# Cross-attention of a two-layer kernel rewritten per half of a pair of key tiles, with 32 rows per head and the maximum brought in by a second turn

## Chip, cores and metric

The kernel runs on one core of one Trainium2 chip. The metric is device time in microseconds (us), the median of several executions. TensorE is called PE, VectorE DVE, ScalarE ACT, GpSimd POOL, SyncE SP. A load of PE's stationary operand is a record of its own (PEld).

## The reference

Layer 0 is attention of x (8 batches, 256 queries, 128 features) over a context of 1601 tokens with 16 heads of 64. Layer 1 is a block of self-attention (causal), cross-attention over the same context, and an MLP. Only the cross-attention is touched. It has 16 heads of 8:

```
h = _ln(x, ln2_g, ln2_b)
q = (h @ ca_wq + ca_bq) * 8 ** -0.5 ; k = y @ ca_wk + ca_bk ; v = y @ ca_wv + ca_bv
q, k = rope(q), rope(k)                         # per head of 8
s = einsum('blhd,bmhd->bhlm', q, k)             # 256 queries x 1601 keys
a = einsum('bhlm,bmhd->blhd', softmax(s), v)
x = x + (a @ ca_wo + ca_bo)
```

## The kernel before

The program runs layer 0, self-attention, cross-attention and the MLP one after the other, each a block of its own. The rotated keys and the values of the cross-attention were made beside layer 0 and lie in DRAM (`kv_scratch`).

Cross-attention is `layer1_attention` with `causal` False. After a norm and the query projection (`normed_projection`), it goes through 32 tasks: 8 batches times 4 groups of 4 heads (HG). A step of the loop works on three tasks at once: it does the scores, exp and value products of task s, finds the maxima of task s+2, and prepares keys and queries of task s+3.

The score products are exact to about float32 with float32r operands: each head has a high and a low part of q and k. Four heads share the 128 rows of the array. In `ksrc` the 128 rows are four blocks of 32 (the 8 features of the 4 heads): k high, k high, k low, and a block of ones. In `qsrc` they are q high, q low, q high, and a block for minus the maximum. PE turns both through pX (L1127, L1131). ACT copies the turned keys to `KX` (L1309, mostly in two copies of 256 columns). The turned queries are multiplied by a mask per head on their way to `QX` (two heads on ACT, L1300, two on DVE, L1407), so that a product of one head meets zeros in the other heads' rows.

- Maxima: 32 items a task (4 heads, 2 tiles of queries, 4 chunks of 402 keys). PE makes 128 x 402 scores in one of two banks `mb` (L1161), DVE reduces them to `mxc` (L1375). After the last, DVE takes minus the maximum (L1379), PE turns it (L1147, a 33rd item), and DVE spreads it into the last rows of `QX` (L1365).
- Scores, keys on the partitions: per key tile of 128 (13 of them, the last 65) two products of 512 columns (L1178) into `st[kt % 2]`; ACT takes exp of 128 x 1024 to `pT`, a ring of four (L1335).
- Values: per key tile four products (each two records) of 32 columns and 256 queries into four parts of pO (L1193). After 13 tiles ACT copies pO to `OT` (L1345), PE turns it (L1282), DVE divides (L1413, L1416). Once a batch two more turns and the output product follow (L1222, L1228) and DVE adds to xs (L1391).

The order on each engine is the order of the program: `places` sets at which key tile the items stand, singly, among scores and values; `ktask` sets where the keys and queries of task s+3 are turned, `kcopy` where ACT copies them. PE waits for `ex` (exp of tile kt) before the scores of tile kt+2 and the values of tile kt. Two of the step's waits are those for `c_red` (a bank of the maxima is free) and `s_mm` (scores are there for exp).

`steps` writes step 0, the steps 29 to 31 out; the 28 between are a loop over the batches, `eng.Fori(0, B - 1)`, of four steps each. The maxima of tasks 0 and 1 come ahead of step 0, over the four banks of `st`.

Of the kernel before, what the change touches and what calls it, by code (L numbers as in the profile page):

```python
# [14 lines left out]
F32 = mybir.dt.float32  # L15
F32R = mybir.dt.float32r
BF16 = mybir.dt.bfloat16
ALU = mybir.AluOpType
ACT = mybir.ActivationFunctionType
AX = mybir.AxisListType  # L20
ds = bass.ds

P = 128
B, LQ, D = 8, 256, 128
LK = 1601
QT = LQ // P
KT = (LK + P - 1) // P
LAST = LK - (KT - 1) * P
NCH = 4
CH = (LK + NCH - 1) // NCH  # L30
CH += CH % 2
CSTART = [min(c * CH, LK - CH) for c in range(NCH)]
# [3 lines left out]
TG = 4  # L36
# [3 lines left out]
H1, HD1 = 16, 8  # L40
KVG = [list(range(t, min(t + 2, KT))) for t in range(0, KT, 2)]
HG = 4
G1 = H1 // HG
R = HG * HD1
# [7 lines left out]
def row_everywhere(row):  # L52

    return row.rearrange("(o n) -> o n", o=1).broadcast_to([P, row.shape[0]])
# [672 lines left out]
def normed_projection(nc, ctx, name, xs, g, beta, w, b, rope, identf, q_hi, q_lo, kv_all, turn_banks, out_banks, eps=1e-5):  # L727
# [4 lines left out]
    NT = B * QT  # L732
    n = len(w)

    def sb(nm, shape, dt=F32):
        return ctx.enter_context(nc.sbuf_tensor(f"{name}_{nm}", shape, dt))

    def sem(nm):
        return ctx.enter_context(nc.semaphore(f"{name}_{nm}"))
# [7 lines left out]
    xh = sb("xh", [P, NT * D])  # L747
    hT = sb("hT", [P, NT * D])
    qs = sb("qs", [P, NT * D])
    rot = sb("rot", [P, NT * D])  # L750
    rotk = sb("rotk", [P, NT * D]) if n > 1 else None
    w_in, st, ag, sd, rs, xn = sem("w_in"), sem("st"), sem("ag"), sem("sd"), sem("rs"), sem("xn")
    t_mm, t_ev, p_mm, p_ev = sem("t_mm"), sem("t_ev"), sem("p_mm"), sem("p_ev")
    r1, r2, r3, q_ready, k1, k2, k_ready = sem("r1"), sem("r2"), sem("r3"), sem("q_ready"), sem("k1"), sem("k2"), sem("k_ready")
# [106 lines left out]
def layer1_attention(nc, name, xs, norm, w, b, q_hi, q_lo, kv_all, kv_dram, wo, bo, nkt, last_w, causal, consts, identf, identb, maskq, maskk):  # L861
# [20 lines left out]
    with ExitStack() as ctx:  # L882
# [3 lines left out]
        def sem(nm):  # L886
# [24 lines left out]

        (project_load, project_vector, project_gpsimd, project_scalar, project_turns, project_products), (
            q_ready, k_ready, projected) = normed_projection(
                nc, ctx, name, xs, *norm, w, b, consts["rope"], identf, q_hi, q_lo, kv_all,
                [st[0][:, 0:512], st[0][:, 512:1024], st[1][:, 0:512], st[1][:, 512:1024]], [mb[0], mb[1], pO])
# [506 lines left out]
            steps(dve, step)  # L1422


def mlp(nc, xs, g, beta, w1, b1, w2, b2, identf, out, eps=1e-5):

    NT = B * QT
# [4 lines left out]
    with ExitStack() as ctx:  # L1432
        def sb(nm, shape, dt=F32):
            return ctx.enter_context(nc.sbuf_tensor(f"mlp_{nm}", shape, dt))

        def sem(nm):
            return ctx.enter_context(nc.semaphore(f"mlp_{nm}"))
# [6 lines left out]
        xh, hT = sb("xh", [P, NT * D]), sb("hT", [P, NT * D])  # L1444
        act_out = sb("gelu", [P, 2, NF, 512])
        banks = [ctx.enter_context(nc.psum_tensor(f"mlp_bank{i}", [P, 512], F32)) for i in range(8)]
        c_in, st, ag, sd, rs, xn = sem("c_in"), sem("st"), sem("ag"), sem("sd"), sem("rs"), sem("xn")
        t_mm, t_ev, f_mm, gl, y_mm, y_ev, stored = (sem("t_mm"), sem("t_ev"), sem("f_mm"), sem("gl"), sem("y_mm"),
                                                    sem("y_ev"), sem("stored"))
        biased = sem("biased")  # L1450
        block = ctx.enter_context(nc.Block())
# [88 lines left out]
def build(nc, x, ctx_in, w, consts, out):  # L1540

    kv_dram = nc.dram_tensor("kv_scratch", (B, P, KT * 2 * D), F32).ap()

    def w1(name):
        return w["L1_xattn_" + name]

    with ExitStack() as ctx:
        def sb(name, shape, dt=F32):
            return ctx.enter_context(nc.sbuf_tensor(name, shape, dt))

        xs = sb("xs", [P, B * QT * D])
        identf = sb("identf", [P, P])
        identb, maskq, maskk = sb("identb", [P, P], BF16), sb("maskq", [P, QT * LQ], BF16), sb("maskk", [P, P], BF16)
        with ExitStack() as layer0:
            xnT = layer0.enter_context(nc.sbuf_tensor("xnT", [P, B * LQ], F32))
            M = layer0.enter_context(nc.sbuf_tensor("M", [P, H0 * D], F32))
            layer0_attention(nc, (x, w["L0_xattn_norm_w"], w["L0_xattn_wq"], w["L0_xattn_wk"], consts["ident"],
                                  consts["mask_q"], consts["mask_k"], xs, xnT, M, identf, identb, maskq, maskk),
                             ctx_in, w["L0_xattn_wv"], w["L0_xattn_wo"], w1("ca_wk"), w1("ca_wv"), w1("ca_bk"),
                             w1("ca_bv"), consts["cos_k"], consts["sin_k"], kv_dram, xs, xnT, M, identf)  # L1560
        q_hi, q_lo = sb("q_hi", [P, B * QT * D], F32R), sb("q_lo", [P, B * QT * D], F32R)
        with ExitStack() as self_attention:
            kv_all = self_attention.enter_context(nc.sbuf_tensor("kv_all", [P, B * QT, 2 * D], F32))
            layer1_attention(nc, "sa", xs, (w1("ln1_g"), w1("ln1_b")), [w1("sa_wq"), w1("sa_wk"), w1("sa_wv")],
                             [w1("sa_bq"), w1("sa_bk"), w1("sa_bv")], q_hi, q_lo, kv_all, None, w1("sa_wo"), w1("sa_bo"),
                             QT, P, True, consts, identf, identb, maskq, maskk)
        layer1_attention(nc, "ca", xs, (w1("ln2_g"), w1("ln2_b")), [w1("ca_wq")], [w1("ca_bq")], q_hi, q_lo, None, kv_dram,
                         w1("ca_wo"), w1("ca_bo"), KT, LAST, False, consts, identf, identb, maskq, maskk)
        mlp(nc, xs, w1("ln3_g"), w1("ln3_b"), w1("fc1_w"), w1("fc1_b"), w1("fc2_w"), w1("fc2_b"), identf, out)


# [37 lines left out]
```

## Time and profile before

| what | us |
|---|---|
| median of 3 runs | 2970.8 (2966.46 to 2970.93) |
| span of the profiled execution | 2971.3 |
| cross-attention, from its first load to the last addition | 2043.7 to 2928.4 |
| first exp of step 0 | 2108.3 |
| busy time of PE in the span | 2821.5 (95%) |
| busy time of DVE, ACT, POOL | 2008.0, 1687.3, 329.2 |

The profiled execution's own time is its span, 2971.3, which lies 0.5 above the median. Matmuls are pipelined and their ends are modelled: for what a product costs, the distance from its start to the start of the next one is read, not its duration. Neighbouring instructions of one kind are merged in a timeline row (x8 is eight of them), and [0.37 <-PE ...] tells how long the engine had stood idle before it and on what.

### The profile page before, as it was taken

To read this page: it belongs to the slowest core of one execution; us is meant where nothing else is said; L and a number is where in the kernel's file an instruction comes from. 1 tells how busy PE (TensorE), PEld (TensorE's weight loads), DVE (VectorE), ACT (ScalarE), POOL (GpSimd) and SP (SyncE) were. 2 spreads that over 40 slices of the span, in tenths; PEclk is the share of its full clock that TensorE was granted. 3 is DMA by queue.
4 is the path that set the end of the run, shared out by engine and by line. 5 is a ranking of instruction groups with operands and counts; after the bars stand their busy time and mean duration, and the time that the engine had idled before them with its cause. 6 is when DMAs were issued, how large, how long until landed. Compare 5 with 4: busy or idle time off the path is not lost. (4 is left out here: it accounts for less than half of the span.)

```text
span 2971.3 us, 60230 instructions
## 1 busy us (share of the span) xinstructions
PE 2821.5 (95%) x20328; PEld 2090.1 (70%) x20328; DVE 2008.0 (68%) x4113; ACT 1687.3 (57%) x4020; POOL 329.2 (11%) x488
## 2 busy tenths in 40 slices
PE   7999999999999999999999994996999999999998
PEld 6888888888888887888888883664555555555554
DVE  5666665666665665666666667777887877788772
ACT  4555655565555555555555552664465656566565
POOL 1101002002002002002002004222111111011100
PEclk9999999999999999999999997998999999999999
DMA  2010000100100100100100000001000000000000
GB/s 73 10 33 6 28 15 5 39 4 5 39 4 5 39 4 7 39 4 6 39 4 8 27 0 15 1 0 34 24 24 2 23 24 1 24 24 23 2 1 23
DMA packets 34769, 51.03 MB, mean 17 GB/s; under 512 B 4200, under 2 KB 31216, under 8 KB 32624
## 3 DMA queue, kind: packets, MB, share of 16 engines
q1 hardware_dynamic: 34672, 49.61, 5.1%
q8 instruction: 77, 1.26, 0.2%
q14 instruction: 20, 0.16, 0.0%
HBM read 26.53 MB, written 14.68 MB: 14 GB/s over the span
## 5 line engine op out<-in xcount | busy, mean ns | idle before, releaser
L636 DVE TENSOR_REDUCE mx<-S 128x1 f32<-128x402 f32 x1024 | 572.5, 572 | 409.6 <-PE S L348 407.5
L532 ACT ACTIVATE prob<-S,negm 128x402 f32<-128x402 f32 (+1 forms) x1024 | 604.6, 594 | 249.2 <-DVE negm L639 247.8
L1375 DVE TENSOR_REDUCE ca_mxc<-ca_mb 128x1 f32<-128x402 f32 x960 | 539.4, 574 | 167.4 <-PE ca_mb L1161 137.7
L439 PE MATMUL tb<-identf,prob 128*128 128x128 f32 (+1 forms) x3328 | 503.4, 274 | 4.8 <-ACT prob L532 4.8
L439 PEld LDWEIGHTS tb<-identf,prob 128*128 128x128 f32 (+1 forms) x3328 | 407.7, 140 | 83.4 <-issue 24.2
L1335 ACT ACTIVATE ca_pT<-ca_st 128x1024 f32<-128x1024 f32 (+1 forms) x416 | 421.6, 1034 | 75.6 <-PE ca_st L1178 75.3
L346 PE MATMUL S<-cTh,qh 128*128 128x402 f32 x1024 | 427.9, 418 | 10.6 <-ACT prob L532 6.6
L540 ACT COPY pT<-tb 128x512 f32<-128x512 f32 (+1 forms) x512 | 215.5, 421 | 380.0 <-PE tb L439 380.0
L645 DVE COPY pT<-tb 128x512 f32<-128x512 f32 x512 | 349.1, 682 | 112.1 <-PE tb L439 112.1
L372 PE MATMUL pO<-pT,V 128*64 128x256 f32 (+1 forms) x3328 | 399.7, 385 | 0.0
L1161 PE MATMUL ca_mb<-ca_KX,ca_QX 128*128 128x402 f32 x960 | 377.5, 409 | 20.4 <-issue 17.8
L348 PE MATMUL S<-cTl,qh 128*128 128x402 f32 x1024 | 356.3, 348 | 0.0
L347 PE MATMUL S<-cTh,ql 128*128 128x402 f32 x1024 | 354.9, 347 | 0.0
L1161 PEld LDWEIGHTS ca_mb<-ca_KX,ca_QX 128*128 128x128 f32 x960 | 181.0, 190 | 208.6 <-issue 130.2
L372 PEld LDWEIGHTS pO<-pT,V 128*64 128x64 f32 (+1 forms) x3328 | 222.6, 137 | 132.2 <-issue 38.0
L1178 PE MATMUL ca_st<-ca_QX,ca_KX 128*128 128x512 f32 (+1 forms) x832 | 272.4, 409 | 2.8 <-DVE ca_mxc L1375 1.6
L1193 PE MATMUL ca_pO<-ca_pT,ca_V 128*32 128x256 f32 (+1 forms) x3328 | 268.9, 396 | 0.1
L346 PEld LDWEIGHTS S<-cTh,qh 128*128 128x128 f32 x1024 | 194.4, 190 | 55.0 <-issue 21.5
L363 PE MATMUL pX<-wv_sb,cT 128*128 (+3 forms) x1664 | 227.3, 275 | 0.0
L311 POOL TENSOR_TENSOR kv<-kv,bkv 128x3328 f32<-128x3328 f32 x8 | 58.4, 7303 | 1474.0 <-ACT kv L569 1474.0
L363 PEld LDWEIGHTS pX<-wv_sb,cT 128*128 128x128 f32 (+1 forms) x1664 | 203.7, 188 | 0.8
L532 ACT ACTIVATION_READ_ACCUMULATOR prob<-S,negm 128x1 f32 x1024 | 203.2, 198 | 0.0
(224 smaller groups left out, 3202.8 us busy)
## 6 DMA issues: line engine op xcount, KB each, us to landing
kv_scratch<-kv SPq DMA_DIRECT2D x8, 1664.0 KB, 6.7
ca_kvb<-kv_scratch SPq DMA_DIRECT2D x8, 1664.0 KB, 6.9
Mr<-M SPq DMA_DIRECT2D x64, 128.0 KB, 2.0
ctx_tok<-in_ctx SPq DMA_DIRECT2D x8, 768.0 KB
out<-xs SPq DMA_DIRECT2D x4, 256.0 KB, 2.3
wq_sb<-in_L_xattn_wq SPq DMA_DIRECT2D x1, 512.0 KB, 3.8
wk_sb<-in_L_xattn_wk SPq DMA_DIRECT2D x1, 512.0 KB, 4.6
wv_sb<-in_L_xattn_wv SPq DMA_DIRECT2D x1, 512.0 KB, 5.1
```

Source lines behind the costliest of these rows:

```text
L346: nc.tensor.matmul(S[:, c, 0:CH], qh[:, slot, h, q], cTh[:, k], start=True, stop=False)
L347: nc.tensor.matmul(S[:, c, 0:CH], ql[:, slot, h, q], cTh[:, k], start=False, stop=False)
L348: nc.tensor.matmul(S[:, c, 0:CH], qh[:, slot, h, q], cTl[:, k], start=False, stop=True).then_inc(s_mm, 1)
L363: last = nc.tensor.matmul(pX[0:w, i * P:(i + 1) * P], cT[:, kt * P:kt * P + w], wv_sb[:, ds(p * P, P)], start=True, stop=True)
L372: last = nc.tensor.matmul(pO[h * HD0:(h + 1) * HD0, 0:LQ], V[0:w, prev, kt, h * HD0:(h + 1) * HD0], pT[prev][h][0:w, kt, :], start=kt == 0 ...
L439: last = nc.tensor.transpose(tb[g % 2][0:w, i * P:(i + 1) * P], prob[:, k % 2, kt * P:kt * P + w], identf[:])
L532: nc.scalar.activation(prob[:, k % 2, c * CH:c * CH + CH - lo], S[:, c, lo:CH], ACT.Exp, bias=negm[:, k % 2:k % 2 + 1], accum_out=dens[:, ...
L636: nc.vector.reduce_max(mx4[:, k % 2, c:c + 1], S[:, c, 0:CH], AX.X).then_inc(mx_c, 1)
L645: nc.vector.tensor_copy(pT[slot][h][:, GROUPS[g][0]:GROUPS[g][-1] + 1, qt * P:(qt + 1) * P], tb[g % 2][:].rearrange("p (n q) -> p n q", n= ...
L1161: last = nc.tensor.matmul(bank[:, 0:CH], QX[:, HG * g + j, qt * P:(qt + 1) * P], KX[:, g, CSTART[c]:CSTART[c] + CH], start=True, stop=True)
L1335: nc.scalar.activation(pT[0:w, i % RING, 0:n], st[i % 2][0:w, 0:n], ACT.Exp).then_inc(ex, 1)
L1375: nc.vector.reduce_max(mxc[:, g % 2, qt, j, c:c + 1], bank[:, 0:CH], AX.X).then_inc(c_red, 1)
```

## The change

Cross-attention gets a function of its own, `cross_attention`. What differs:

- A head has 32 rows of its own: one for minus the maximum (ones in the keys), 8 each for the three products of parts, and 7 zeros. Four heads are again 128 rows. No masks: after a turn ACT copies the 32 rows of each head into their place in a buffer whose other rows were zeroed once (`QM` for the maxima, `QS` for the scores; four copies each).
- The maximum: DVE writes minus the maximum straight into the first column of each head in `qsrc`, and the queries are turned a second time (unit "S"), into `QS`. The 33rd item and the DVE operations on `QX` are gone.
- Two key tiles form a pair (7 pairs a step, the last with one tile). `st[hp]` holds the scores of two heads (hp 0 or 1) for both tiles; exp is over 1024 columns of it. PE waits for exp of half hp before it makes half hp of the next pair, and the 16 value products of a pair stand together, behind the second half's scores.
- Items stand as 2, 2 and 1 in a pair, two in the last one: `ITEMS_AT`.
- Keys are prepared for 8 heads (two tasks) at a time, in two slots; V and the kv load are doubled as well.
- ACT copies turned keys 512 columns at a time, one group in each of the third to sixth pairs, between the two exps; the four copies of "S" stand there in the second pair, those of "Q" after the last.
- All users of pX form one written order, `PX_ORDER`, each waiting for the one before it.
- All steps are written out, -3 to 31, with constant waits: no loop. Steps -2 and -1 do the maxima of tasks 0 and 1 over the two banks `mb`.
- `normed_projection` uses the buffer of `xh` for `rot` as well.

```diff
@@ normed_projection @@
-    rot = sb("rot", [P, NT * D])
+    rot = xh
@@ new: cross_attention @@
+    ITEMS_AT = [(2, 2, 1)] * 6 + [(2, 0, 0)]
...
+        ksrc = sb("ksrc", [P, 2, KT, 2 * HG, 32])
+        qsrc = sb("qsrc", [P, 2, QT, H1, 32])
+        V = sb("V", [P, 2, KT, 2 * HG, 32])
+        KX = sb("KX", [P, G1, KT * P], F32R)
+        QM = sb("QM", [P, 2, HG, LQ], F32R)
+        QS = sb("QS", [P, 2, HG, LQ], F32R)
+        pT = sb("pT", [P, 2, 2, 1024])
...
+            for q in (QM, QS):
+                nc.gpsimd.memset(q[:].bitcast(F32), 0.0).then_inc(clear, 1)
+            nc.gpsimd.memset(ksrc[:, 0], 0.0).then_inc(blank, 1)
...
+            def values_in(hb):
+                bb, hf, slot = hb // 2, hb % 2, hb % 2
+                if hb >= 2:
+                    pool.wait_ge(pv, (2 * (hb - 2) + 2) * KP)
...
+            for hb in range(2, 2 * B):
+                keys(hb)
+                if hb % 2 == 0:
+                    queries(hb // 2)
+                values_in(hb)
...
+            def max_items(t, items):
+                for m in items:
+                    qt, c, j = m // (NCH * HG), m // HG % NCH, m % HG
+                    at = t * NI + m
...
+                    if at >= 2:
+                        pe.wait_ge(m_red, at - 1)
+                    nc.tensor.matmul(mb[m % 2][:, 0:CH], QM[:, t % 2, j, qt * P:(qt + 1) * P],
+                                     KX[:, t % G1, CSTART[c]:CSTART[c] + CH], start=True, stop=True).then_inc(m_mm, 1)
+            def key_scores(t, kp, hp):
+                at = half(t, kp, hp)
...
+                if at >= 2:
+                    pe.wait_ge(ex, at - 1)
+                for kk in range(2):
+                    kt = 2 * kp + kk
...
+                    last = nc.tensor.matmul(st[hp][0:wd, kk * 512:(kk + 1) * 512], KX[:, t % G1, kt * P:kt * P + wd],
+                                            QS[:, t % 2, 2 * hp:2 * hp + 2, :].rearrange("p j q -> p (j q)"), start=True, stop=True)
+                last.then_inc(st_mm, 1)
...
+            for s in range(-3, TASKS):
+                live = s >= 0
+                closes = s >= 1 and (s - 1) % G1 == G1 - 1
...
+                for kp in range(KP):
+                    nt, nk = (s, kp + 1) if kp + 1 < KP else (s + 1, 0)
+                    max_items(s + 2, items_of(kp, 0))
+                    if kp == 1 and closes:
+                        turn_output(s - 1)
+                    if kp == 2 and closes:
+                        project_output(s - 1)
+                    if live:
+                        key_scores(nt, nk, 0)
+                    if kp == 0 and s >= 1:
+                        turn_values(s - 1)
+                    max_items(s + 2, items_of(kp, 1))
+                    if live:
+                        key_scores(nt, nk, 1)
+                        values(s, kp)
+                    max_items(s + 2, items_of(kp, 2))
+                    if kp == 0:
+                        turn_queries(s + 1, "S")
+                    if 1 <= kp <= 4:
+                        turn_keys(s + 3, kp - 1)
+                    if kp == 5:
+                        turn_queries(s + 3, "Q")
...
+            def shifted_copy(t):
+                act.wait_ge(x_mm, PX_AT["S", t] + 1)
+                for j in range(HG):
+                    rows = slice(32 * j, 32 * j + 32)
+                    last = nc.scalar.copy(QS[rows, t % 2, j, :], pX[rows, 0:LQ])
+                last.then_inc(x_act, 1)
...
+            for s in range(-3, TASKS):
+                for kp in range(KP):
+                    probabilities(s, kp, 0)
+                    if kp == 0 and s >= 1:
+                        values_copy(s - 1)
+                    if kp == 1:
+                        shifted_copy(s + 1)
+                    if 2 <= kp <= 5:
+                        keys_copy(s + 3, kp - 2)
+                    probabilities(s, kp, 1)
+                    if kp == 1 and s >= 1 and (s - 1) % G1 == G1 - 1:
+                        output_copy(s - 1)
+                queries_copy(s + 3)
```

## Rows read from the trace of the kernel before

**Rows 1.** The page, its first line.

```profile
span 2971.3 us, 60230 instructions
```

**Rows 2.** View by windows: busy us (count) of each engine, PE's granted clock, DMA.

```profile
2091.00:2108.00 17.00, 15.03 (x47) 9.24 (x47) 16.54 (x33) 3.54 (x8) 5.47 (x12) 0.80 0.03 7
2108.00:2136.00 28.00, 27.43 (x182) 14.87 (x181) 18.73 (x33) 15.70 (x24) 2.60 (x6) 0.88 0.15 58
2136.00:2160.00 24.00, 23.93 (x180) 13.09 (x178) 19.59 (x38) 15.02 (x22) 2.66 (x5) 1.00 0.00 1
```

**Rows 3.** ACT's timeline, the copy of pO that ends each step: start, duration.

```profile
2135.56 0.37 ACT L1345 COPY ca_OT<-ca_pO 128x256 f32<-128x256 f32 x1 [1.97 <-PE ca_pO L1193]
...
2236.23 0.37 ACT L1345 COPY ca_OT<-ca_pO 128x256 f32<-128x256 f32 x1 [1.95 <-PE ca_pO L1193]
2266.61 0.37 ACT L1345 COPY ca_OT<-ca_pO 128x256 f32<-128x256 f32 x1 [1.97 <-PE ca_pO L1193]
...
2367.69 0.37 ACT L1345 COPY ca_OT<-ca_pO 128x256 f32<-128x256 f32 x1 [1.98 <-PE ca_pO L1193]
...
2867.61 0.37 ACT L1345 COPY ca_OT<-ca_pO 128x256 f32<-128x256 f32 x1 [1.97 <-PE ca_pO L1193]
```

**Rows 4.** Waits: total us, times, longest; whole span, then from 2867.

```profile
PE ca_mb L1161 <- issue: 17.8, 4, 4.8
...
PEld ca_pO L1193 <- issue: 12.0, 37, 0.4
```

**Rows 5.** PE's timeline inside a step, and in the written-out tail.

```profile
2505.58 0.63 PE L1161 MATMUL ca_mb<-ca_KX,ca_QX 128*128 128x402 f32 x2
...
2506.70 0.45 PE L1161 MATMUL ca_mb<-ca_KX,ca_QX 128*128 128x402 f32 x1
...
2507.94 0.60 PE L1131 MATMUL ca_pX<-identf,ca_ksrc 128*128 128x128 f32 x4
2508.29 0.43 PE L1161 MATMUL ca_mb<-ca_KX,ca_QX 128*128 128x402 f32 x1
...
2509.88 0.45 PE L1161 MATMUL ca_mb<-ca_KX,ca_QX 128*128 128x402 f32 x1
2510.16 0.63 PE L1178 MATMUL ca_st<-ca_QX,ca_KX 128*128 128x512 f32 x2
2510.63 0.35 PE L1161 MATMUL ca_mb<-ca_KX,ca_QX 128*128 128x402 f32 x1
...
2511.47 0.45 PE L1161 MATMUL ca_mb<-ca_KX,ca_QX 128*128 128x402 f32 x1
...
2906.77 0.73 PE L1178 MATMUL ca_st<-ca_QX,ca_KX 128*128 128x512 f32 x2
2907.43 1.07 PE L1193 MATMUL ca_pO<-ca_pT,ca_V 128*32 128x256 f32 x16
2908.43 0.73 PE L1178 MATMUL ca_st<-ca_QX,ca_KX 128*128 128x512 f32 x2
```

**Rows 6.** ACT's timeline: copies of turned keys and queries, and an exp.

```profile
2062.40 0.58 ACT L1309 CAST ca_KX<-ca_pX 128x512 fp32r<-128x512 f32 x1 [0.75 <-PE ca_pX L1131]
...
2066.81 1.57 ACT L1300 ACTIVATE ca_QX<-ca_pX,ca_hmask 128x256 fp32r<-128x256 f32 x4 [3.25 <-PE ca_pX L1127]
...
2508.57 0.37 ACT L1309 CAST ca_KX<-ca_pX 128x256 fp32r<-128x256 f32 x1 [1.80 <-PE ca_pX L1131]
2508.84 1.03 ACT L1335 ACTIVATE ca_pT<-ca_st 128x1024 f32<-128x1024 f32 x1
```

**Rows 7.** DVE's timeline: maxima in the prologue and in a step.

```profile
2074.57 15.69 DVE L1375 TENSOR_REDUCE ca_mxc<-ca_st 128x1 f32<-128x402 f32 x32
...
2506.07 1.69 DVE L1375 TENSOR_REDUCE ca_mxc<-ca_mb 128x1 f32<-128x402 f32 x3 [0.37 <-PE ca_mb L1161]
```

**Rows 8.** POOL's timeline in the prologue.

```profile
2061.83 2.07 POOL L1048 COPY ca_qsrc<-q_hi 128x64 f32<-128x64 f32 x2 [3.94 <-DVE q_lo L811]
...
2088.73 4.38 POOL L1035 MEMSET ca_V<- 128x1248 f32 x4
```

More of the change, by code:

```diff
@@ L1566, in build @@
                              QT, P, True, consts, identf, identb, maskq, maskk)
-        layer1_attention(nc, "ca", xs, (w1("ln2_g"), w1("ln2_b")), [w1("ca_wq")], [w1("ca_bq")], q_hi, q_lo, None, kv_dram,
-                         w1("ca_wo"), w1("ca_bo"), KT, LAST, False, consts, identf, identb, maskq, maskk)
+        cross_attention(nc, xs, (w1("ln2_g"), w1("ln2_b")), [w1("ca_wq")], [w1("ca_bq")], q_hi, q_lo, kv_dram,
+                        w1("ca_wo"), w1("ca_bo"), consts, identf)
         mlp(nc, xs, w1("ln3_g"), w1("ln3_b"), w1("fc1_w"), w1("fc1_b"), w1("fc2_w"), w1("fc2_b"), identf, out)
```

286 lines of the change are left out of this document (added).

## The prediction

> **What bounds the kernel now.** I began with the page, for the span: 2971.3 us [rows 1]. The median of the runs is 2970.8 us, so the profiled execution stands 0.5 us above it, and what lies around the span is taken as unchanged; the sum starts from 2971.3. The edit touches only cross-attention, which starts at 2043 and hands over at 2928, so next I read that part. The view by windows shows three stages [rows 2]: a prologue with VectorE (DVE) busy 16.54 of 17.00 us and TensorE (PE) waiting at a granted clock of 0.80, a first step at 0.88, then steps at 1.00 in which PE is busy for 23.93 of 24.00 us. Then I read ScalarE's (ACT's) timeline for the copy of pO, which comes once a step [rows 3]. Between 2266.61 and 2367.69 there are four steps, 25.27 us each (three of about 24.7 and one of 26.6 that also carries the output of a batch). Between 2135.56 and 2867.61 there are 28 steps in 732.05 us. At 25.27 they would be 707.6, so 24.5 us are something else. The list of waits names it [rows 4]: PE stood still four times, up to 4.8 us, waiting for nothing but its own instructions. The step from 2236.23 to 2266.61 (30.38 us) has one. These places are where the loop over batches jumps back; two of its six jumps show none.
>
> Last comes PE's timeline inside a step, for what each piece costs when nothing holds it [rows 5]. A maximum product ("item") 0.28 (2509.88 to 2510.16); the two score products of a key tile 0.47 (to 2510.63); an item and the eight value products 0.84 (to 2511.47), so 0.57 for the block. That is 1.60 per key tile with two items, thus 20.8 for 13 tiles. A third item adds 0.29 at six tiles (1.7), the bias turn 0.14, the key turns 0.35 for each group of four (2507.94 to 2508.29), 1.1 with the short one, query and output turns 0.3. Sum 24.05 against 24.7 measured: PE's own work sets the step, and about 0.7 are waits for DVE. Such a wait is seen at 2506.70: two items left from 2505.58 on, and the next use of the first one's bank came 1.12 later. DVE's row [rows 7] divides this: the maximum starts 0.49 after the product, lasts 0.57, and the bank is free about 0.06 after. Before, items stand mostly singly with other work between them, so this is rarely paid.
>
> **The change, part by part.** PE's count of products does not change: 32 items, 26 score products, 52 value products a step, two turns of queries in place of two of the maximum. The zeros beside a head are streamed as the masked zeros were, at the same width. Two PE terms move:
> - Value products of two key tiles stand together. Sixteen in a row took 1.00 (2907.43 to 2908.43) [rows 5] against 2 x 0.57; six pairs save 0.8.
> - The bias turn (0.14) becomes the second query turn (0.15, an estimate from the same length of turn): 0.
>
> Unhindered, a full pair of key tiles costs: items a and b 0.51 (0.28 and, as each score product of 0.47/2, 0.23 behind another), scores 0.47, items c and d 0.51, scores 0.47, values 1.00, item e 0.29, key turns 0.35 = 3.60. Without its turns it is 3.25: five such, the sixth with half the scores (2.78), the seventh with two items, four scores and one block of values (2.0), and 1.6 of turns give 22.7 a step, 1.35 less than before's 24.05. If that were all, it would be faster.
>
> Two waits are added, both in each pair.
> *Banks of the maxima.* e goes 0.64 before a (key turns between). Its maximum runs from -0.15 to 0.42, so b, which reuses e's bank, leaves at 0.48 and not 0.24. b's maximum starts at 0.97 and ends at 1.54; d needs that bank: it leaves at 1.60 and not 1.46. Together 0.38, so the pair takes 3.98. Queued behind d on PE are the second scores and all values.
> *ACT's order.* ACT does exp of half 0, then the copy of turned keys, then exp of half 1, and PE's second scores and the values wait for the latter. The keys were turned at the end of the pair before (-0.35). From turn to copy 0.63 (2507.94 to 2508.57) [rows 5, 6], copy of 512 wide 0.58 less 0.10 overlap [rows 6], exp 1.04, release 0.05: the second scores can leave at 1.85, where the bank rule puts them at 1.91. The two limits coincide; with weights that are no longer loaded ahead I take 4.07 for such a pair.
> In the second pair ACT has four copies of 32 rows in that place. A copy of 256 wide lets the next instruction start 0.27 later (2508.57 to 2508.84) [rows 6]; four are 1.08; with 0.45 from turn (-0.19) to copy and exp, scores leave at 2.4 instead of 2.0 and expose their weights (0.66 and not 0.47, as at 2906.77 [rows 5]): 2.4 + 0.66 + 1.00 + 0.29 + 0.35 = 4.7. The upper bound for a copy is the masked one, four in 1.57 [rows 6]: +0.5.
> The step: first pair 3.84 (it has no e before it), second 4.7, third and fourth 4.07 each, fifth 3.79 (short key group), sixth 3.95 (one score product per half, but e close before b), last 2.42. Sum 26.8. Every fourth step carries the output, whose turn now waits for the four copies before it in pX and whose projection waits for the key copy: +0.6, so 0.15 on average. 27.0 against 25.27: **+1.73 for each of 30 steps, +52.**
>
> DVE loses the bias row (1.2) and two heads of queries (0.7) a step; it is not last in any wait but the banks', so this is costed at nothing, under PE's 3.6 per pair; without that cover nothing would be lost either, as it only shrinks. POOL (GpSimd) is busy 2.66 of 24.00 us [rows 2], and twice that would still leave it idle. In its queue one thing stands behind another: values_in waits for the values of two tasks before, and the next keys stand behind it, still a step (27 us) early. SP issues the kv loads one batch ahead, never waited for after the first. Sharing `rot` with `xh` adds no wait: the turns that read xh precede the projections that DVE has already waited for. Cost 0 in both attention stages.
>
> **Loops gone.** The steps are written out, so PE never jumps back: **-24.5** [rows 3, 4]. The Trainium skill ("Runtime: NRT & Kernel Launch", instruction fetch mechanics) says fetching ahead is sequential and a taken branch outside the window stalls. By it all six jumps might pay, 6 x 5.1 = 31 by the 30.38 row; the trace has four, and I keep 24.5.
>
> **Prologue.** Before, four banks fed DVE, 32 maxima in 15.69 us, 0.49 each [rows 7]. After, items of tasks 0 and 1 use two banks, 1.12 per two: 0.56 each, 64 x 0.07 = +4.5. POOL first clears two query buffers and a key buffer. 4.38 us for four of 1248 wide [rows 8] gives 1.8 + 1.8 + 2.9 us, before the kv load lands; but the copies into query slots then meet DVE's long operations, where a 64-wide copy takes 1 to 2 us [rows 8], and I put the first item 2 us later than DVE is free. **+7**, bounds 0 and 15 (at 0.80 clock each product is longer by up to 0.17).
>
> **Tail.** Two steps without items were scores plus values per tile; sixteen at once saves 0.14 a pair, and exp at 1.0 per half is then nearly the bound, about **-3**.
>
> Sum: 2971.3 + 52 - 24.5 + 7 - 3 = **3003**.
>
> **Rivals.**
> *The waits do not appear* (faster). If e, b and d never meet (DVE's start closer to the product than 0.49) and ACT's copies slip under PE's values, a step is 22.7 + 0.15, the waits of 0.7 as before and 0.7 in the second pair: 24.25, 30 x -1.02 = -31; with -24.5, +7, -3: 2920. It decides from a step under 25.95, which is 3.1 of waits where the forecast has 4.2. For it: before, waits for DVE were only 0.7 in a plain step. Against: the 1.12 is seen on the two-bank scheme, and the ACT chain alone gives 0.63 + 0.48 + 1.04 + 0.05 + 0.47 + 1.00 + 0.29 = 3.96 a pair with a key copy. 0.22.
> *The clock falls.* More small pauses on PE may lower the granted clock. The first step (2108 to the copy at 2135.56), at 0.88, took 27.6 against 24.7 at 1.00 [rows 2, 3]; +2.9 on 30 steps: 3003 + 87 = 3090. For it: 0.80 in the prologue, where each item waited for DVE. Against: steps with 0.4 us pauses stayed at 1.00. 0.12. The Trainium skill ("TensorE: Matmul & The Clock Gate", a second failure mode) says that PE idling briefly between groups while it cycles through PSUM banks makes the clock swing; the prologue agrees with it, 0.80, the steady steps with pauses of half a microsecond do not, 1.00.
> *Straight code starves.* If each step waited once for its instructions as at the jump: 5.1 x 32 = 163, 3166. The last three steps are already written out, and from 2867 on PE's longest wait for issue is 0.4 [rows 4]: 0.03.
> *No change that can be told*, waits of 3.1 a step, between the two: 0.05.
>
> **How the numbers follow.** Forecast 0.58, own range 2980 to 3030 (0.7 a step each way). About 0.2% (6 us) is what this measurement can tell. Faster 0.22, same 0.05, slower 0.73. The range for 8 in 10 takes in part of the faster rival and most of the clock: 2935 to 3080.
>
> **What would show it.** Distance of the pO copies near 27.0 (forecast), 24.3 (rival); no wait of PE for issue near 5 us; in a pair, item d 1.1 after b; second scores right behind the exp that follows the key copy; value blocks of sixteen at 1.00; clock 1.00. It is wrong if DVE starts sooner after a product than 0.49, if ACT's copies overlap better, or if the clock drops.

## The result, and the profile after

The changed kernel takes 3046.15 us (median of 4 runs, 3039.29 to 3047.69) against 2968.63 (4 runs on the same chip, 2961.01 to 2970.93): a ratio of 1.0252, 95% interval 1.023 to 1.0275. It is slower, as forecast, and inside the wide range of 2935 to 3080, but outside the forecast's own 2980 to 3030: the move is 75 us between the two profiled executions and 78 between the medians, where 32 was forecast.

The page's first line (against [rows 1]): the span is 3045.9, 74.6 over the 2971.3 of before.

```profile
span 3045.9 us, 57031 instructions
```

ACT's copy of pO (now L1761) ends each step, as in [rows 3]. The first, and the one that ends the last step with full work:

```profile
2156.49 0.37 ACT L1761 COPY ca_OT<-ca_pO 128x256 f32<-128x256 f32 x1
...
2962.62 0.37 ACT L1761 COPY ca_OT<-ca_pO 128x256 f32<-128x256 f32 x1
```

These copies cut the 74.6 into four parts; "before" is read from the same copies of the old kernel.

| stretch | before | after | difference | forecast |
|---|---|---|---|---|
| to the first pO copy | 2135.56 | 2156.49 | +20.9 | +7 + 1.73 = +8.7 |
| 29 steps | 756.18 | 806.13 | +49.95 | 29 x 1.73 - 24.5 = +25.7 |
| last two steps | 33.07 | 33.80 | +0.7 | -3 |
| after the last copy | 46.49 | 49.48 | +3.0 | 0 |

The forecast's 30 steps are step 0, which lies in the first stretch, and the 29 of the second. So the steps missed by 24.2, the first stretch by 12.2 and the end by 6.7: 43.1 in all, the distance from 3045.9 to 3002.8, which is the forecast before it was rounded. A plain step is now 27.73 and one with a batch's output 28.05 (27.81 on average over four); none is longer than 28.07, while before four of six jumps back had cost 5.5 to 7.4 us.

The executions do not all reach cross-attention at the same time. Self-attention's last addition on DVE starts at 2042.95 before and at 2044.38 after:

```profile
2044.38 0.42 DVE L1391 TENSOR_TENSOR xs<-xs,sa_st 128x256 f32<-128x256 f32 x1 [2.10 <-PE sa_st L1228]
```

So 1.4 of the 20.9 are there before cross-attention begins. Ahead of that addition only the buffer `rot` differs between the two kernels, and with one and the same code the new kernel's runs below take 251.2 to 253.1 for self-attention, against 251.4 before; whether the shared buffer has a part in the 1.4 is not shown. Counted from that addition, the first maximum starts 36.4 later and not 31.6 (+4.8). From it to the first exp of step 0 are 47.3 and not 33.8 (+13.5), and from there to the first pO copy 28.4 and not 27.2 (+1.2).

The windows (columns as in [rows 2]): the prologue in two parts, and a step.

```profile
2075.00:2100.00 25.00, 16.31 (x39) 9.80 (x39) 19.78 (x29) 1.97 (x4) 10.96 (x10) 0.50 0.19 68
2100.00:2128.00 28.00, 24.82 (x59) 14.78 (x60) 21.23 (x40) 6.33 (x16) 3.72 (x6) 0.50 0.00 0
2156.00:2184.00 28.00, 26.02 (x189) 14.37 (x181) 17.79 (x36) 17.88 (x28) 0.00 (x0) 1.00 0.00 1
```

In the steps the granted clock is 1.00, as before. From 2075 to 2128, which holds all maxima of the prologue, it is 0.50, PE's lower level of 1.2 GHz, where before it was 0.80.

The waits from 2200 to 2900 (total us, times, longest), against [rows 4]:

```profile
PEld ca_mb L1622 <- DVE ca_mxc L1797: 122.6, 321, 0.6
PEld ca_mb L1622 <- issue: 70.0, 170, 0.4
...
PEld ca_st L1638 <- ACT ca_pT L1730: 16.5, 19, 0.9
```

No wait for issue is longer than 0.4, so straight code does not starve. The new waits are those forecast: item products wait for a bank of the maxima, score products for exp.

PE's timeline of the second pair of a step (items a to a, 2299.07 to 2304.25) and of the third (2304.25 to 2308.41), against [rows 5]:

```profile
2299.07 0.43 PE L1622 MATMUL ca_mb<-ca_KX,ca_QM 128*128 128x402 f32 x1
2299.76 0.45 PE L1622 MATMUL ca_mb<-ca_KX,ca_QM 128*128 128x402 f32 x1 [0.27 <-DVE ca_mxc L1797]
2300.05 0.63 PE L1638 MATMUL ca_st<-ca_QS,ca_KX 128*128 128x512 f32 x2
2300.52 0.81 PE L1622 MATMUL ca_mb<-ca_KX,ca_QM 128*128 128x402 f32 x2
2301.94 0.73 PE L1638 MATMUL ca_st<-ca_QS,ca_KX 128*128 128x512 f32 x2 [0.61 <-ACT ca_pT L1730]
2302.60 1.07 PE L1655 MATMUL ca_pO<-ca_pT,ca_V 128*32 128x256 f32 x16
2303.60 0.45 PE L1622 MATMUL ca_mb<-ca_KX,ca_QM 128*128 128x402 f32 x1
2303.89 0.60 PE L1593 MATMUL ca_pX<-identf,ca_ksrc 128*128 128x128 f32 x4
2304.25 0.93 PE L1622 MATMUL ca_mb<-ca_KX,ca_QM 128*128 128x402 f32 x2
2305.01 0.63 PE L1638 MATMUL ca_st<-ca_QS,ca_KX 128*128 128x512 f32 x2
2305.48 0.81 PE L1622 MATMUL ca_mb<-ca_KX,ca_QM 128*128 128x402 f32 x2
2306.13 0.70 PE L1638 MATMUL ca_st<-ca_QS,ca_KX 128*128 128x512 f32 x2
2306.76 1.07 PE L1655 MATMUL ca_pO<-ca_pT,ca_V 128*32 128x256 f32 x16
2307.76 0.46 PE L1622 MATMUL ca_mb<-ca_KX,ca_QM 128*128 128x402 f32 x1
...
2308.41 0.42 PE L1622 MATMUL ca_mb<-ca_KX,ca_QM 128*128 128x402 f32 x1
```

ACT's timeline beside it, against [rows 6]:

```profile
2299.35 1.49 ACT L1754 CAST ca_QS<-ca_pX 32x256 fp32r<-32x256 f32 x4 [1.80 <-PE ca_pX L1608]
2300.86 1.94 ACT L1730 ACTIVATE ca_pT<-ca_st 128x1024 f32<-128x1024 f32 x2
2304.53 0.59 ACT L1737 CAST ca_KX<-ca_pX 128x512 fp32r<-128x512 f32 x1 [1.72 <-PE ca_pX L1593]
2305.01 1.95 ACT L1730 ACTIVATE ca_pT<-ca_st 128x1024 f32<-128x1024 f32 x2
```

The third pair can be walked along the ring: item e at 2303.60, turn 0.29 later, copy 0.64 after that, exp 0.48 after the copy's start (2305.01), second scores 1.12 after exp's start (2306.13), values 0.63 later because their weights were not loaded ahead, item e again 1.00 later. That is 4.16. In the second pair the copy of 0.48 is replaced by four of 32 rows that last 1.49 together: exp starts at 2300.86 and not 2299.83, and PE waits 0.61 for it. From item a to item a the pair takes 5.18.

DVE at the start of the prologue, against [rows 7], and PE beside it:

```profile
2080.83 1.06 DVE L1797 TENSOR_REDUCE ca_mxc<-ca_mb 128x1 f32<-128x402 f32 x2
2082.20 1.06 DVE L1797 TENSOR_REDUCE ca_mxc<-ca_mb 128x1 f32<-128x402 f32 x2 [0.31 <-PE ca_mb L1622]
```

```profile
2082.83 1.19 PE L1622 MATMUL ca_mb<-ca_KX,ca_QM 128*128 128x402 f32 x2 [0.19 <-DVE ca_mxc L1797]
```

Two maxima every 1.37 us, thus 0.69 for one where four banks had given 0.49. The first starts 6.3 later than before (2074.57), 1.4 of it from the later arrival.

### The profile page after: what moved, and what is told of

Read it like the earlier page. It is cut to its first block and busy times, and to the rows that moved or that the text cites. A ratio compares the mean times of both kernels' runs of the same rounds, so it can differ in the third digit from the quotient of the medians.

```text
span 3045.9 us, 57031 instructions
## 1 busy us (share of the span) xinstructions
PE 2852.4 (94%) x20328; PEld 2116.7 (69%) x20328; DVE 1941.7 (64%) x4052; ACT 1752.0 (58%) x4151; POOL 323.9 (11%) x393
## 5 line engine op out<-in xcount | busy, mean ns | idle before, releaser
L1797 DVE TENSOR_REDUCE ca_mxc<-ca_mb 128x1 f32<-128x402 f32 x1024 | 553.6, 574 | 306.3 <-PE ca_mb L1622 288.2
L1622 PE MATMUL ca_mb<-ca_KX,ca_QM 128*128 128x402 f32 x1024 | 433.9, 442 | 56.9 <-DVE ca_mxc L1797 46.7
L439 PEld LDWEIGHTS tb<-identf,prob 128*128 128x128 f32 (+1 forms) x3328 | 407.6, 140 | 83.4 <-issue 24.2
L645 DVE COPY pT<-tb 128x512 f32<-128x512 f32 x512 | 349.5, 683 | 112.1 <-PE tb L439 112.1
L1622 PEld LDWEIGHTS ca_mb<-ca_KX,ca_QM 128*128 128x128 f32 x1024 | 195.3, 194 | 278.2 <-DVE ca_mxc L1797 176.5
L1638 PE MATMUL ca_st<-ca_QS,ca_KX 128*128 128x512 f32 (+1 forms) x832 | 272.3, 410 | 17.3 <-ACT ca_pT L1730 17.1
L1655 PE MATMUL ca_pO<-ca_pT,ca_V 128*32 128x256 f32 (+1 forms) x3328 | 226.7, 387 | 0.0
```

The costliest lines, as they stand in the source:

```text
L439: last = nc.tensor.transpose(tb[g % 2][0:w, i * P:(i + 1) * P], prob[:, k % 2, kt * P:kt * P + w], identf[:])
L645: nc.vector.tensor_copy(pT[slot][h][:, GROUPS[g][0]:GROUPS[g][-1] + 1, qt * P:(qt + 1) * P], tb[g % 2][:].rearrange("p (n q) -> p n q", n= ...
L1622: nc.tensor.matmul(mb[m % 2][:, 0:CH], QM[:, t % 2, j, qt * P:(qt + 1) * P], KX[:, t % G1, CSTART[c]:CSTART[c] + CH], start=True, stop=Tru ...
L1797: nc.vector.reduce_max(mxc[:, t % 2, qt, j, c:c + 1], mb[m % 2][:, 0:CH], AX.X).then_inc(m_red, 1)
```

## Experiments

Each ratio is to runs of before on the same chip, so differences of medians carry the chips' differences as well. The other columns are read from each kernel's trace. The fourth is the start of self-attention's last addition. Up to there after and e2 to e9 have the same code, and yet it moves from 2039.6 to 2044.4. So the first pO copy is counted from it.

| kernel | us | ratio to before, 95% interval | last addition | from it to first pO copy | plain / output step |
|---|---|---|---|---|---|
| before | 2968.6 | 1 | 2042.95 | 92.6 | 24.72 / 26.57, and jumps |
| after | 3046.2 | 1.0252 (1.023 to 1.0275) | 2044.38 | 112.1 | 27.73 / 28.05 |
| e1 before, steps written out | 2942.0 | 0.9917 (0.9886 to 0.9948) | 2038.30 | 92.7 | 24.82 / 26.44 |
| e2 four banks in the prologue | 3027.2 | 1.0207 (1.0175 to 1.0238) | 2042.06 | 97.4 | 27.70 / 28.03 |
| e3 items and scores alternate | 3059.0 | 1.0307 (1.0274 to 1.0339) | 2042.10 | 112.9 | 28.10 / 28.98 |
| e4 copies behind the second exp | 3013.6 | 1.0159 (1.0128 to 1.019) | 2040.78 | 110.7 | 26.63 / 27.87 |
| e5 e3 and e4 | 2986.1 | 1.0068 (1.0045 to 1.009) | 2041.77 | 109.7 | 25.37 / 28.02 |
| e6 four copies of the same rows | 3028.6 | 1.0212 (1.0177 to 1.0247) | 2041.94 | 111.3 | 27.25 / 27.70 |
| e7 e5 and e2 | 2972.5 | 1.0023 (1.0008 to 1.0038) | 2041.94 | 94.9 | 25.38 / 28.01 |
| e8 earlier start | 3042.7 | 1.0255 (1.0232 to 1.0279) | 2039.64 | 111.1 | 27.71 / 28.05 |
| e9 e7, e8, and copies moved back | 2973.6 | 1.0018 (1.0004 to 1.0031) | 2043.08 | 96.6 | 25.37 / 28.01 |

**e1: the old kernel without its loop.** The function serves self-attention as well, whose loop is written out with it.

```diff
-            with eng.Fori(0, B - 1) as b:
+            for b in range(B - 1):
```

> The kernel before with its 28 looped steps of cross-attention written out and nothing else changed (self-attention too, as both use the same steps). Theory: the four waits of PE for its own code, 24.5 us with what follows them, vanish: 2944 us against 2969 (0.9917), and the copies of pO stand 24.7 apart, 26.6 where a batch closes. Rival, straight code must be fetched as well and pays the same elsewhere: 2969 within 6.

It took 29 us less than before on the same chip (2970.98), and is the fastest kernel of this study. In the trace cross-attention's 29 steps take 730.29 against 756.18: -25.9, where the prediction put -24.5. The last addition of self-attention stands 4.65 sooner as well, but only 1.2 of that lie in self-attention, whose loop is gone too (250.2 from DVE's first instruction in it to that addition, against 251.4); the other 3.5 lie ahead of it, in layer 0, whose code is the same. The longest wait of PE for its own instructions is gone from the list for PE's products, whose largest entry from 2131 to 2900 is now

```profile
PE ca_pX L1222 <- DVE ca_A L1416: 6.1, 8, 0.8
```

So the term of the jumps was right, and with it the price of the rewrite itself is larger than the two kernels' difference: 3046 against 2942, of which the 1.2 in self-attention are no part of the rewrite. That four of six jumps paid, and not all, holds too: against 24.84 for the same step in e1, the six steps behind a jump had taken 5.5, 0.2, 6.1, 7.4, 0.2 and 6.8 more. The Trainium skill ("Runtime: NRT & Kernel Launch", instruction fetch mechanics) has a taken branch stall only where its target is outside the window already fetched; the four dear jumps agree with it, and what let two be cheap no run here shows.

**e2: four banks for the first maxima.** The items of tasks 0 and 1 take the four halves of `st` in turn, as before the change.

```diff
-                    if at >= 2:
-                        pe.wait_ge(m_red, at - 1)
-                    nc.tensor.matmul(mb[m % 2][:, 0:CH], ...
+                    ahead = 4 if t < 2 else 2
+                    if at >= ahead:
+                        pe.wait_ge(m_red, at - ahead + 1)
+                    nc.tensor.matmul(item_bank(t, m)[:, 0:CH], ...
...
                 if s == 0:
+                    pe.wait_ge(m_red, 2 * NI)
```

> The changed kernel, with the maxima of tasks 0 and 1 over the four banks of st instead of the two of mb. Theory: two banks at half clock set the prologue (two items in 1.37 us); with four DVE takes one in 0.49, so 64 items last 33 us instead of 47, and the time falls by 13 us to 3033. Rival, the late start and the half clock set it and not the banks: at most 3 us less.

The medians differ by 19 us and the ratios by 13, where 13 were expected. In the trace the way from self-attention's last addition to the first pO copy is 14.7 shorter (97.4 against 112.1). From the first maximum to the first exp are 32.2 and not 47.3, though PE now also waits for all maxima before the first scores, which go into the same banks. DVE no longer pauses between maxima, and the clock is higher:

```profile
2078.09 8.46 DVE L1804 TENSOR_REDUCE ca_mxc<-ca_st 128x1 f32<-128x402 f32 x17
```

```profile
2075.00:2100.00 25.00, 19.97 (x67) 12.70 (x68) 24.88 (x47) 5.46 (x13) 12.04 (x14) 0.77 0.19 68
2100.00:2125.00 25.00, 22.16 (x117) 12.62 (x115) 17.57 (x36) 11.62 (x19) 0.00 (x0) 0.93 0.00 1
```

17 maxima in 8.46 are 0.50 each. The second window reaches into step 0. The prologue's 0.69 came from having two banks. That a product at the lower clock frees its bank later, and so makes the pauses longer, fits the 0.69 against the 0.56 read in a step, but was not tried by itself.

**e3: items and score products alternate.** Item b moves between the two score products of the first half, d between those of the second.

```diff
-                    max_items(s + 2, items_of(kp, 0))
+                    max_items(s + 2, i0[:1])
...
-                        key_scores(nt, nk, 0)
+                        key_scores(nt, nk, 0, (s + 2, i0[1:]))
```

> The changed kernel, with items b and d of each pair between the two score products of their half instead of behind a and c. Banks never make PE wait long. Theory, bank rule and ACT's order coincide in the pairs with a key copy: those stay at 4.1 us, only the first, sixth and last pair gain, together about 1.2 us a step: 3012 us. Rival, the banks alone hold the pair: it falls to 3.7 in all pairs, 3 us a step: 2955.

It went the other way, 13 us slower by the medians, where both theories had it faster. PE's timeline of a pair with a key copy (item e at 2304.76 and at 2309.10, 4.34):

```profile
2307.26 0.50 PE L1640 MATMUL ca_st<-ca_QS,ca_KX 128*128 128x512 f32 x1 [0.30 <-ACT ca_pT L1744]
2307.59 0.35 PE L1622 MATMUL ca_mb<-ca_KX,ca_QM 128*128 128x402 f32 x1
```

The second scores still start when exp ends, so nothing is gained ahead of them; and item d (2307.59), which had stood in the shadow of that wait, now stands behind it. ACT's order binds, and the bank rule was hidden under it.

**e4: copies behind the second exp.**

```diff
+                    probabilities(s, kp, 1)
                     if kp == 1:
                         shifted_copy(s + 1)
                     if 2 <= kp <= 5:
                         keys_copy(s + 3, kp - 2)
-                    probabilities(s, kp, 1)
```

> The changed kernel, with ACT's copies of turned keys and of the second turn behind the exp of half 1 instead of ahead of it. Theory, the two limits coincide: the second pair falls from 5.16 to about 4.1, pairs three to five stay near 4.1 for the banks' sake, 1.1 us a step: 3013 us. Rival, ACT alone holds the pairs: all fall to 3.6 to 3.7, 3 us a step: 2955.

33 us less, as expected, but partly by luck: the 29 steps give 25.2 of the 35 between the two profiled executions, and 3.6 are an earlier arrival at cross-attention. A plain step gains the 1.1 that was expected, one with an output only 0.2. A pair with a key copy takes 4.09 (2320.54 to 2324.63), and here it is the bank rule that holds it:

```profile
2320.54 0.93 PE L1622 MATMUL ca_mb<-ca_KX,ca_QM 128*128 128x402 f32 x2
2321.30 0.63 PE L1638 MATMUL ca_st<-ca_QS,ca_KX 128*128 128x512 f32 x2
...
2322.41 0.63 PE L1638 MATMUL ca_st<-ca_QS,ca_KX 128*128 128x512 f32 x2
```

From item a to the first scores are 0.76, where two items side by side need 0.51. The two rules lie 0.07 apart in such a pair (4.16 and 4.09); that is the small part of the 1.1 that a plain step gains. Most comes from the pair with the four copies, which no longer stand between PE and the exp it waits for: from them to the first key copy it is 4.31 and not 5.18. Step 30 gains as well, 16.78 against 19.52 (see the tail below).

```profile
2316.51 1.49 ACT L1754 CAST ca_QS<-ca_pX 32x256 fp32r<-32x256 f32 x4 [0.57 <-PE ca_pX L1608]
...
2320.82 0.59 ACT L1737 CAST ca_KX<-ca_pX 128x512 fp32r<-128x512 f32 x1 [0.79 <-PE ca_pX L1593]
```

**e5: both.** The edits of e3 and e4.

> The changed kernel with both edits of the two runs before: b and d between score products, ACT's copies behind the exp of half 1. Theory, two limits that coincide: with both gone the pairs fall from 4.16 to about 3.7, the sixth and the second by more, a step from 27.8 to about 23.9: 2928 us, where the two edits alone summed to +13 and -33. Rival, a third limit of the same size stands behind them (PE's own work with its exposed weight loads): pairs stay at 4.0, 3010.

2986, between the 2928 of the theory and the 3010 of the rival. The interaction is there: alone the edits gave +13 and -33, together -60 (by the ratios +16, -28 and -55). The size was missed twice. The plain step is 25.37, still above the 24.82 of e1, since PE's work in the new order is not the 3.60 a pair that the prediction summed:

```profile
2314.50 0.42 PE L1622 MATMUL ca_mb<-ca_KX,ca_QM 128*128 128x402 f32 x1
2314.76 0.39 PE L1640 MATMUL ca_st<-ca_QS,ca_KX 128*128 128x512 f32 x1
2315.09 0.45 PE L1622 MATMUL ca_mb<-ca_KX,ca_QM 128*128 128x402 f32 x1
...
2315.88 0.40 PE L1640 MATMUL ca_st<-ca_QS,ca_KX 128*128 128x512 f32 x1
2316.21 1.07 PE L1664 MATMUL ca_pO<-ca_pT,ca_V 128*32 128x256 f32 x16
```

The pair is 3.86 (item e at 2313.35 and at 2317.21), with 0.33 behind the last score product of each half where 0.24 was summed, and 0.26 to 0.28 behind an item. And the steps with an output went to 28.0; e9 asks why.

**e6: do the four copies overlap?** All four copies of the second turn read and write rows 0 to 31. The scores of three of the four heads are thereby left out; the work is the same in number and size.

```diff
-                    last = nc.scalar.copy(QS[rows, t % 2, j, :], pX[rows, 0:LQ])
+                    last = nc.scalar.copy(QS[0:32, t % 2, j, :], pX[0:32, 0:LQ])
```

> The changed kernel, but the four copies of the second turn all take the 32 rows of the first head, so that no copy starts on other partitions than the one before; the scores of a group's other three heads are left out and those of the first stand in their place. Theory A, ACT doesn't overlap a copy with one that starts on other partitions: four in 1.49 us become 1.2, the second pair loses 0.3, 9 us in all: 3037. Theory B, copies of this size never overlap: 1.49 and 3046.

Four copies take 1.16 and not 1.49, exp starts 1.06 after the first of them and not 1.51, and the step shrinks by 0.48, where 0.3 were expected:

```profile
2321.20 1.16 ACT L1754 CAST ca_QS<-ca_pX 32x256 fp32r<-32x256 f32 x4 [1.79 <-PE ca_pX L1608]
2322.26 1.93 ACT L1730 ACTIVATE ca_pT<-ca_st 128x1024 f32<-128x1024 f32 x2
```

A copy that starts on other partitions than the one before it starts when that one has ended (0.37 each); on the same partitions it starts 0.26 after it. The edit moved what is read and what is written together, so which of the two counts is not shown. The prediction's 0.27 came from a 128-row copy followed by an exp, both from partition 0 [rows 6]. The Trainium skill ("VectorE: DVE Perf Modes", two Vector instructions with no wait between them) states for VectorE that an instruction whose input or output starts in another group of 32 partitions than the last one's is held until all earlier ones have finished; here ACT's four copies behave as if held by such a rule, 1.49 against 1.16.

**e7: the three edits together.** e5 with the banks of e2.

> The changed kernel with the two edits and the four banks in the prologue. If the effects add: 2928 - 19 = 2909 us, faster than the kernel before by 2.1%. If the prologue's late start or clock come back once the rest is denser: 2928.

2972.5, 14 us under e5 and 1.0023 of before: the rewrite is brought to within 0.4% of the old kernel (the interval's upper end), but stays 30 us above e1. The expectation of 2909 had kept the plain step of e5's expectation and missed with it.

**e8: the start of the prologue.** PE waits for the output weights only before its first step, and the second batch's load starts after the first batch's keys are split.

```diff
+                if bb == 1:
+                    sp.wait_ge(k_ready, 1)
...
-            pe.wait_ge(c_in, 32)
...
             pe.wait_ge(projected, B * QT)
+            pe.wait_ge(c_in, 32)
```

> The changed kernel, but TensorE no longer begins cross-attention by waiting for the output weights and bias (it waits for them only before its first step), and the load of the second batch's keys and values starts once the first batch's high and low parts of the keys are made. Theory A: the late start of the prologue (VectorE free for the first maximum at 2080.8, 6.2 us later than before) comes from the two loads of 1.7 MB that share the queues with the small one that TensorE waits for, so the first pO copy comes 4 to 6 us sooner: 3041, ratio 1.024. Theory B: the start is set by VectorE's own long operations and the clearing on GpSimd beside them, and the two loads do not matter: the first pO copy moves by less than 1.5 us, 3045. In both the step stays 27.7.

Theory B holds. The first pO copy stands 5.8 sooner than in after, which looks like theory A, but 4.7 of that were there before cross-attention began: self-attention's last addition starts at 2039.64 and not 2044.38. Counted from it, the first maximum comes 1.0 sooner and the first pO copy 1.1. The medians differ by 3.5, and the ratio to before is 1.0255 against 1.0252: no gain in time is shown. PE's first turn does start behind DVE and no longer behind the load, 7.2 after that addition and not 9.6 (after first, then three rows of e8):

```profile
2054.01 3.42 PE L846 MATMUL ca_st<-identf,ca_xh 128*128 128x128 f32 x16 [9.67 <-DMA ca_bo<-in_L_xattn_ca_bo]
```

```profile
2039.64 0.42 DVE L1391 TENSOR_TENSOR xs<-xs,sa_st 128x256 f32<-128x256 f32 x1 [1.70 <-PE sa_st L1228]
...
2046.85 4.13 PE L846 MATMUL ca_st<-identf,ca_xh 128*128 128x128 f32 x16 [7.24 <-DVE ca_xh L779]
...
2075.13 1.06 DVE L1798 TENSOR_REDUCE ca_mxc<-ca_mb 128x1 f32<-128x402 f32 x2
```

Of the 2.4 that the turn gains, 1.0 reaches the first maximum. The two edits were made at once; which of them moved the turn stays open.

**e9: why the output steps stay at 28.** e7 and e8, and in output steps the copies of the second and third pair between the exps again.

```diff
+                    between = kp <= 2 and s >= 1 and (s - 1) % G1 == G1 - 1
+                    if not between:
+                        probabilities(s, kp, 1)
...
+                    if between:
+                        probabilities(s, kp, 1)
```

> The kernel with all three edits (items and score products alternate, copies of ScalarE behind the second exp, four banks in the prologue), with the earlier start as well and, in the seven steps that carry a batch's output, the copies of the second and third pair back between the two exps. Theory A: those steps take 28.0 against 25.4 because the turn of the output waits for the four copies, which stand behind the second exp; put back, they take about 27.0: 7 x -1.0, and 5 less in the prologue: 2960. Theory B: in those steps the extra time is TensorE's wait for VectorE's division and addition, whatever ScalarE's order: they stay at 28, and only the prologue gains: 2967. Both stay above the old kernel with its steps written out (2942).

Both theories missed. The steps stay at 28.01, but not for DVE:

```profile
2219.31 0.38 PE L1613 MATMUL ca_pX<-identf,ca_qsrc 128*128 128x128 f32 x2
...
2221.27 0.44 PE L1685 MATMUL ca_pX<-identf,ca_A 128*128 128x128 f32 x2 [1.40 <-ACT ca_QS L1776]
...
2225.97 0.71 PE L1692 MATMUL ca_pX<-ca_wo,ca_AT 128*128 128x128 f32 x4 [0.49 <-ACT ca_KX L1759]
```

The output's turn needs pX right behind the second query turn, and the four copies need it for 1.9 after that turn, wherever the exp stands. PE waits 1.40 there and 0.49 at the projection. The wait was 1.39 in e7 too, where the second exp stood ahead of the copies. Placing the output's turn later was not tried. The earlier start did not show here either: the first maximum is at 2079.27 against 2077.55 in e7, since cross-attention began 1.1 later (2043.08 against 2041.94) and DVE's stretch from the projections to the addition of the bias took 15.6 against 13.7; why is open.

## Why the prediction was right in sign and short in size

**The bound and the jumps**: right. PE's order set the steps, and e1 gave 25.9 for the loop's 24.5. The four steps that served as the measure hold one of the cheap jumps (25.03), so the price was read a little low; and the 5.1 of one jump set a plain step against the average, while against e1's plain step it is 5.5.

**The two waits per pair**: the mechanism was right. Pairs with a key copy take 4.16 and 4.15, against 4.07; first, fifth and sixth 3.87, 3.83 and 3.97, against 3.84, 3.79 and 3.95; blocks of sixteen values 1.00. That the bank rule and ACT's order coincide is what e3, e4 and e5 show: each alone gives +13 and -33, both -60. The 4.07 was chosen by eye above the bank's 3.98; ACT's ring with its own exposed weights (0.66, which the prediction used one pair earlier) gives 0.29 + 0.63 + 0.48 + 1.04 + 0.05 + 0.66 + 1.00 = 4.15.

**The step that failed: what the four copies cost.** The four copies of the second pair were priced at 1.08, from one start to the next, with 1.57 as upper bound; exp starts 1.51 after the first of them. The pair took 5.18 and not 4.7, 0.48 of the 0.89 by which the plain step, 27.73, passed the summed 26.84. Over 29 steps that is 13.9 of the 24.2. The row that served as the middle was of a copy and an exp that both begin at partition 0; e6, where all do, has 1.06, so the 1.08 was right for copies that this kernel does not make. The rest of the step is small: the two pairs with a full key copy 0.17 together, and the last pair 0.15 (2.57 and not 2.42). The last pair holds no copy that PE waits for: PE waits 0.26 there for a bank, and four score products in a row take 1.02 where twice 0.47 is 0.94. The output was priced at 0.6 for every fourth step and cost 0.32, which gives 2 back.

**The prologue**: +20.9 for +8.7. Two terms were too small. The bank rule's 0.56 per item was read at a clock near full and used for a stage at half of it: the maxima to the first exp cost 13.5 more than before, where 64 x 0.07 = 4.5 was forecast, and e2 gives 14.7 back. The late start, put at 2, is 4.8 counted from self-attention's last addition: PE's first turn stands 2.2 later, behind the load of the bias, and DVE's addition of the bias just ahead of the first maximum takes 3.91 against 2.32. Why it takes longer is open; it does in every run of the new kernel. e8 took the wait for the load away and gained 1.0. Step 0 cost 1.2 of its 1.73, and 1.4 are the later arrival.

**The tail**: +0.7 for -3. Step 31 gained (14.28 against 16.24 before), step 30 lost (19.52 against 16.83), and this had been left out: the four copies stand in a pair with no items on PE, which then waits 2.16, and here comes back at a lower clock, 0.57 from 2968 to 2972.

```profile
2968.69 1.22 PE L1638 MATMUL ca_st<-ca_QS,ca_KX 128*128 128x512 f32 x2 [2.16 <-ACT ca_pT L1730]
2969.84 1.94 PE L1655 MATMUL ca_pO<-ca_pT,ca_V 128*32 128x256 f32 x16
2971.71 1.24 PE L1638 MATMUL ca_st<-ca_QS,ca_KX 128*128 128x512 f32 x4
```

Sixteen value products take 1.87 here and 1.00 elsewhere. e4, with the copies behind the exp, has 16.78. e2 has the same wait of 2.16 in step 30 with the clock at 1.00 throughout, and 18.15: the wait costs about 1.4, the clock the other 1.4, and why it fell in one and not in the other is open. Of the 3.0 behind the last copy, 1.9 are in the MLP, whose code did not change: its first sixteen wide products take 9.07 against 7.13, at a granted clock of 0.86 from 3012 to 3027, where before the like stretch had 1.00. What set the clock apart there was not tested; this last stretch takes 47.2 to 49.8 in the variants of the new kernel, 49.5 in after.

**The rivals**: the step of 27.8 excludes the one without waits (24.3), the clock of 1.00 in the steps the second, and the longest wait for issue, 0.4, the third. The clock did fall, but in the prologue, in step 30 and in the MLP.

## What to carry to other kernels

When an edit gives an in-order engine several small operations in a place that another engine waits for, price each by a row of the same kind that also steps across partitions the same way; an overlap seen between other neighbours is not theirs. Where two waits fall at the same point of a ring, taking one away shows nothing, or a loss: try both. And before crediting a rewrite, run the old kernel with the part that comes along (here the written-out steps) alone: it was the largest gain in this change, and on its own it made the kernel about 0.8% faster. When one trace is set against another, count from an event that both share just ahead of the edit: in e8 the edit seemed to give 5.8 and gave 1.1.

## What was unexpected of the hardware

- Four copies of 32 x 256 from PSUM on ScalarE take 1.49 us when each starts 32 partitions further, and 1.16 us when all start at partition 0.
- With two banks in the prologue the granted clock stayed at 0.50 for 53 us with PE recorded as busy 65% (16.31 of 25.00) and then 89% (24.82 of 28.00) of the time, its waits for a bank being 0.19 each at 2082.83; with four banks it was 0.77, then 0.93 in a stretch that reaches into step 0. The Trainium skill ("TensorE: Matmul & The Clock Gate", a second failure mode) names pauses between groups while banks are cycled as a cause of a swinging clock; the trace agrees in the cause, as four banks lift the clock, and shows a clock that stays down rather than swings.
- Two of six jumps back of the same loop cost 0.2 us, the other four 5.5 to 7.4.
